# A graph layer on eight cores: the odd chunks of adj issued from a second queue

## The edit

The loop over the chunks is moved into a function that takes the issuing engine. SP issues x and the even chunks; GpSimd, after it has set its constants, issues the odd chunks on its own queue, with the same waits for the ring's slots.

```diff
+        def fetch(queue, c):
+            if c.index >= SLOTS:
+
+                queue.wait_ge(chunk_multiplied, c.index - SLOTS + 1)
+                queue.wait_ge(chunk_summed, c.index - SLOTS + 1)
+            src = adj[c.at * P:(c.at + c.width) * P].rearrange("(p n) -> p n", p=P)
+            queue.dma_start(ring[:, c.slot, 0:c.width], src).then_inc(chunk_landed[c.slot], 16)
+
         @block.sync
         def _(sp):
             sp.dma_start(x_sb[:, :, :], x[:, :, :]).then_inc(x_landed, 16)
-            for c in CHUNKS:
-                if c.index >= SLOTS:
-
-                    sp.wait_ge(chunk_multiplied, c.index - SLOTS + 1)
-                    sp.wait_ge(chunk_summed, c.index - SLOTS + 1)
-                src = adj[c.at * P:(c.at + c.width) * P].rearrange("(p n) -> p n", p=P)
-                sp.dma_start(ring[:, c.slot, 0:c.width], src).then_inc(chunk_landed[c.slot], 16)
+            for c in CHUNKS[0::2]:
+                fetch(sp, c)
...
         @block.gpsimd
         def _(pool):
...
+            for c in CHUNKS[1::2]:
+                fetch(pool, c)
```

## What the kernel has to compute

```python
deg = clip(sum(adj, axis=1) + 1, 1)
h_neigh = (adj @ x + x) / deg
z = concat([x, h_neigh], axis=1) @ W + b
r = relu(z)
h = r / max(norm(r, axis=1), 1e-12)
out = layernorm(x + h, axis=-1)
```

## Baseline

| what | value |
|---|---|
| median of 3 runs | 126.45 us (124.64 to 126.73) |
| profiled execution | 125.92 us, span of its slowest core 124.3 us |
| spans of the 8 cores | 121.7 to 124.3 us |
| PE busy | 92.1 us (74%) |
| DVE busy | 73.2 us (59%) |
| GpSimd (POOL) busy | 1.0 us (1%) |
| bytes moved on the slowest core | 36.12 MB, mean 291 GB/s |

### One profiled run, no edit

The page is one execution under the profiler, slowest core; times in us unless marked ns, Lnnn a source line. Parts: engine busy times, 40 slices in busy tenths (PEclk is TensorE's granted clock), DMA queues, the critical chain, the costliest instruction groups (busy, mean ns, idle before and its releaser), DMA issues.

```text
span 124.3 us, 2181 instructions; the slowest of 8 cores (121.7 to 124.3 us)
## 1 busy us (share of the span) xinstructions
PE 92.1 (74%) x744; PEld 48.3 (39%) x744; DVE 73.2 (59%) x89; ACT 21.9 (18%) x59; POOL 1.0 (1%) x9
## 2 busy tenths in 40 slices
PE   0000497789999999999999989984964585896820
PEld 0000121655465444446545457721220121785810
DVE  2000033777777777777569557899895475843241
ACT  0000500031111223111112330500240000103510
POOL 3000000000000000000000000000000000000000
PEclk9999999999999999999999999999999999999999
DMA  2998999999999999999999999999999999997120
GB/s 74 239 283 272 322 328 351 315 335 357 348 319 336 349 340 339 356 260 290 286 314 311 296 345 336 286 314 338 358 323 309 324 325 324 320 302 252 57 79 11
DMA packets 12394, 36.12 MB, mean 291 GB/s; under 512 B 1504, under 2 KB 2272, under 8 KB 12256
## 3 DMA queue, kind: packets, MB, share of 16 engines
q1 hardware_dynamic: 12096, 35.69, 89.3%
q10 hardware_dynamic: 288, 0.30, 1.2%
HBM read 35.72 MB, written 0.26 MB: 290 GB/s over the span
## 4 chain that ended last, share of the span: by engine, by line
SPq 41%; PE 25%; DMA 24%; issue 6%; DVE 2%; ACT 1%; DVEq 0%; ACTq 0%
SPq L196 39%; DMA ring<-adj 24%; PE hT_ps L429 12%; PE last_ps L458 4%; PE last_ps L440 3%; PE z_self_ps L474 3%; PE z_self_ps L501 2%; ACT xT L227 1%; PE hT_ps L490 1%; PE hT_ps L483 1%; PE zn_ps L490 1%; SPq L194 1%; SPq L193 1%; SPq L189 0%; DVE out_sb L400 0%
## 5 line engine op out<-in xcount | busy, mean ns | idle before, releaser
L429 PE MATMUL hT_ps<-ring,x_sb 128*64 128x512 f32 (+1 forms) x256 | 59.9, 569 | 23.7 <-DMA ring<-adj 23.0
L306 DVE TENSOR_TENSOR sums<-sums,ring 128x2048 f32<-128x2048 f32 (+1 forms) x28 | 56.7, 2025 | 22.0 <-DMA ring<-adj 21.6
L429 PEld LDWEIGHTS hT_ps<-ring,x_sb 128*64 128x64 f32 x256 | 17.1, 138 | 50.6 <-issue 48.1
L300 DVE TENSOR_TENSOR sums<-ring 128x1024 f32<-128x1024 f32 (+1 forms) x4 | 4.4, 1090 | 16.1 <-DMA ring<-adj 16.1
L440 PE MATMUL last_ps<-xw,ring 128*64 128x65 f32 x256 | 9.8, 223 | 1.7 <-DMA ring<-adj 1.2
L458 PEld LDWEIGHTS last_ps<-identity,x_sb 128*128 128x128 f32 x64 | 7.7, 191 | 6.3 <-issue 6.3
L474 PEld LDWEIGHTS z_self_ps<-w_neigh_pair,x_pairs 128*128 128x128 f32 x64 | 7.7, 191 | 6.3 <-issue 6.3
L440 PEld LDWEIGHTS last_ps<-xw,ring 128*64 128x64 f32 x256 | 8.8, 137 | 2.8 <-issue 2.3
L474 PE MATMUL z_self_ps<-w_neigh_pair,x_pairs 128*128 128x128 f32 x64 | 9.3, 288 | 0.0
L458 PE MATMUL last_ps<-identity,x_sb 128*128 128x128 f32 x64 | 9.3, 288 | 0.0
L240 ACT ACTIVATE xw<-z_self_ps 128x512 f32<-128x512 f32 x8 | 4.8, 597 | 18.1 <-PE z_self_ps L474 18.1
(11 more groups left out here) (42 smaller groups left out, 27.5 us busy)
## 6 DMA issues: line engine op xcount, KB each, us to landing
ring<-adj SPq DMA_DIRECT2D x32, 512.0 KB, 19.0
ring<-adj SPq DMA_DIRECT2D x32, 384.0 KB, 16.7
ring<-adj SPq DMA_DIRECT2D x14, 256.0 KB, 11.6
x_sb<-x SPq DMA_DIRECT2D x1, 2048.0 KB, 11.0
ring<-adj SPq DMA_DIRECT2D x4, 128.0 KB, 13.2
out<-out_sb ACTq DMA_DIRECT2D x1, 224.0 KB, 2.9
params_sb<-params ACTq DMA_DIRECT2D x1, 64.0 KB, 11.1
out<-out_sb SPq DMA_DIRECT2D x1, 32.0 KB, 1.5
```

The source lines that it names most:

```text
L300: nc.vector.tensor_tensor(part[:, to * half:(to + 1) * half], src[:, 0, :], src[:, 1, :], ALU.add).then_inc(chunk_summed, n)
L306: nc.vector.tensor_tensor(to, to, src, ALU.add).then_inc(chunk_summed, n)
L429: last = nc.tensor.matmul(hT_ps[g][half * D:(half + 1) * D, 0:c.cols], x_sb[:, j, :], ring[:, c.slot, s * c.cols:(s + 1) * c.cols], start= ...
```

## On the chip

The kernel now needs 4.3% more time.

The changed kernel takes 130.67 us (130.53 to 131.26) beside 125.8 us for the kernel before, whose median is now of four runs. It is slower, by 4.9 us in the medians. The ratio, taken over runs in the faster of the chip's two states alone, is 1.0426, with an interval of 1.0339 to 1.0513. On another chip it was 1.0409 (1.0314 to 1.0504). So ratios are compared, and a time in an experiment's timeline can be set beside one of the two profiles here only roughly.

What follows compares the result with a forecast made beforehand. Transfers were taken to bound the kernel where the change acts. A middle shift of 3 us less 2.0 us hidden gave +1.0 us, near 127.5 us, 8 times in 10 between 124.3 and 131.5 us.

Steps and rivals of the forecast that it cites:

- the path of the loss: End of group 1: even chunks land later, PE and DVE follow them, and any shift beyond about 2.0 us moves the end.
- The bytes take as long from two queues as from one: DMA engines, already full at 318 to 328 GB/s: 36 MB last as long, so a second issuer removes nothing.
- What changes is the order, and it acts through the end of group 1: Chunk landings: even chunks come later, PE and DVE follow them, and DVE closes group 1 later than 116.9 us.
- The odd chunks get ahead because x goes before the even chunks: Start of the queues: x, 2048 KB, precedes only the even chunks, so odd ones run up to 2048 KB ahead.
- a shift of 1.6 us: Even chunks' landing if x gets the larger share, its rows being 16 KB against 4 KB: one chunk of 512 KB.
- A shift of 3 us: Even chunks' landing: the middle shift taken for the forecast, 3.0 - 2.0 = +1.0 us at the end.
- The slower case of the prediction: Equal shares while x arrives: even chunks up to 6.4 us later, +4.4 us, 130.8 us; slower by over 2%: 0.38.
- A shift is hidden up to 2.0 us, because DVE is idle so long before the last group's degree: DVE after closing group 1 at 116.9 us: idle 1.96 us before the last group's degree at 118.84 us.
- The rest moves the end one to one: Kernel's end: whatever part of the shift exceeds about 2.0 us is added in full, +1.0 us for 3 us.
- Two queues might fill the engines better while x arrives: Arrival of x: 325 in place of 289 GB/s saves 1.3 us, 125.1 us; faster by over 2%: 0.12.
- The likeliest case: Whole kernel: a middle shift of 3 us gives +1.0 us, near 127.5 us; no change within 2%: 0.50.

## Looking back

### Why the prediction was partly right

The forecast was 127.5 us, between 124.3 and 131.5 us, with no change within 2% as the likeliest (0.50) and a loss of over 2% at 0.38. The 130.67 us lie in the range, near its upper end, and the path of the loss was foreseen; what sets it off was not.

The main cause of the measured 130.67 us (against 125.8 us) is the order in which the chunks land. The DMA engines take packets from the two queues one for one: 1187 from GpSimd's and 1189 from SP's between 62 and 90 us. In groups 1 and 2 GpSimd's packets are twice as large as SP's (6144 against 3072 B, 4096 against 2048 B), so its odd chunks got 5.83 MB where the even ones got 3.27 MB. The odd chunks ended 16 us ahead; those of group 2 passed the even ones of group 1, and group 1 closed 6.5 us late. In place of 4.3%, the same split cost 0.65% with packets made equal in group 1, 1.2% with all chunks of group 2 given back to SP, and 0.47% with two chunks of three dealt to GpSimd and the packets left unequal.

In the Trainium skill, the page "DMA: Bandwidth & Descriptors" says, in the section "Queues, rings and completion order", that each DMA engine goes round the queues that have work and takes a whole packet from one before it switches. The counts above agree.

Point by point:

- *The bytes take as long from two queues as from one.* Right: 332, 322 and 325 GB/s stand beside 328, 318 and 319 before. The Trainium skill says the same on the page "DMA: Bandwidth & Descriptors", in the section "Issuing engines are not separate DMA queues": transfers of all issuing engines run on the same 16 DMA engines, and several issuers save only the time to issue. The trace agrees as to the rate. Here the second queue had a cost too, by the order.
- *What changes is the order, and it acts through the end of group 1.* Right, and this is what carried the range.
- *The odd chunks get ahead because x goes before the even chunks.* Wrong for the lead that cost the time; this is the step that failed. x landed 11.5 us after its issue, against 11.0 us before. In the first 8 us GpSimd's queue moved a single packet, although its first issue began at 2.29 us, and so x had most of the engines. For that case the prediction had a shift of 1.6 us, and group 0 was near it: all through it the odd chunks were 1 to 2.6 us ahead (chunk 31 landed 1.1 us ahead of chunk 30). The lead of 16 us came in group 1, where the packets differ. The prediction did look at the rows' sizes, for x against the chunks, but had no term for two queues that cut the same rows into different packets.
- *A shift of 3 us.* Mis-sized: the last pair of group 1 was added 6.29 us later. The slower case of the prediction, with equal shares while x arrives, had 6.4 us, for 2048 KB of odd chunks. That this size fits is luck: what passed the even chunks of group 1 were the odd chunks of group 2, which happen to be 2 MB too.
- *A shift is hidden up to 2.0 us, because DVE is idle so long before the last group's degree.* Right: group 1 closed 6.53 us later and the last group's degree came 4.52 us later.
- *The rest moves the end one to one.* Nearly: 0.88 us came on top, because ACT was still at group 1's output when the last group asked for its norm.
- *Two queues might fill the engines better while x arrives.* They did not: 288 GB/s between 4 and 16 us, against 289.

The likeliest case, 127.5 us, took a middle shift of 3 us. The slower case of the same sum, 130.8 us, is near the 130.67 us measured, but its reason, the place of x, is not what happened.

### What to carry to other kernels

Where one set of transfers is dealt to two queues and the consumer takes them in order, compare the bytes that each queue gets in a stretch with the bytes dealt to it, and do so for each shape of transfer. Equal numbers of transfers keep step only if the packets of both queues are alike; otherwise deal them by the ratio of the packets, or keep a later stage out of the faster queue. Where the DMA engines are full already, as here, a second queue brings no rate, and any drift between the queues is paid at the first place that needs both.

### What was not expected of the hardware

In the runs here GpSimd's queue joined rows shorter than 4096 B into larger packets and SP's did not: rows of 3072 B went by two in packets of 6144 B, of 2048 B by two and of 1024 B by four in 4096 B, while 4096 B stayed one row; SP's packets were one row each, from 1024 B up to x's 16384 B. The page counts 10731 packets in place of 12394 for the same 36.12 MB.

GpSimd's first transfer was slow to begin: issued at 2.29 us, its queue had moved one packet by 8 us and 113 more by 13 us. The queues from 2 to 8 us, with x in q1 and GpSimd's chunks in q0:

```profile
q1 hardware_dynamic: 82, 1.34, 80.1%
...
q0 software_dynamic: 1, 0.00, 0.9%
```

So GpSimd's chunks hardly held x up. What the time went into was not tested.
